# Gates of a delta rule in two parts of eight tiles: the first in the stage before, the second in the rule's second round

### What does this kernel compute?

```python
# x: 4 sequences of 512 tokens, 128 channels; 8 heads of 128
beta = jax.nn.sigmoid(bb)                      # bb, aa: x @ b_w.T, x @ a_w.T, 8 columns each
g = -jnp.exp(A_log) * jax.nn.softplus(aa + dt_bias)
alpha = jnp.exp(g)
def step(S, inp):
    q_t, k_t, v_t, beta_t, alpha_t = inp
    S = S * alpha_t[..., None, None]
    kv = jnp.einsum('bhk,bhkv->bhv', k_t, S)
    S = S + jnp.einsum('bhk,bhv->bhkv', k_t, (v_t - kv) * beta_t[..., None])
    return S, jnp.einsum('bhk,bhkv->bhv', q_t, S)
```

### What does the change do?

The buffers and tensors of the gates outlive both stages. Scores, chain and exponentials work on 8 tiles at a time. Part 0 is computed inside the token mix, around its last sequence; its transpose and rows come at the start of the delta rule. Part 1's scores come at the end of the first round, and its chain, in three pieces, its transpose and its rows in the second. Stores and loads of head 0 go by parts; part 1's rows have semaphores of their own, and rounds 3 and 4 wait for those. The V taps of the first round move to the place that they have in the other rounds.

```diff
 def token_mix(...):                       # TensorE
                     to_tokens(g)
                     if g + 2 < B:
                         receive(g + 2)
+                    if g == B - 1:
+                        pe.wait_ge(join_up.evacuated, 2)
+                        pe.wait_ge(relu_ready, 3)
+                        gates.scores(pe, 0, gate_bank)
                     if g > 0:
                         turn(g - 1)
                                           # ScalarE
-                for g in range(1, B):
-                    join_up.evacuate(act, g, turn_bank)
+                join_up.evacuate(act, 1, turn_bank)
+                gates.strength(act, 0, gate_bank)
+                gates.exponent_of_rates(act)
+                gates.exponent(act)
+                join_up.evacuate(act, 2, turn_bank)
+                gates.decay(act, 0)
+                join_up.evacuate(act, 3, turn_bank)
                                           # VectorE
+                gates.rates(dve)
                 mix(0)
                 for g in range(B):
+                    if g == B - 1:
+                        gates.chain_to_exponent(dve, 0, gate_bank)
                     add(g)
                     if g + 1 < B:
                         mix(g + 1)
+                    if g == B - 1:
+                        gates.chain_to_series(dve)
+                        gates.chain_to_decay(dve, 0)
                     join_up.normalize(dve, g)
+                gates.minus_strength(dve, 0)
...
 class Gates:
+    def make_rows(self, dve, p, bank):
+        v, used = self.nc.vector, slice(0, P // 2)
+        if p == 0:
+            v.memset(self.zeros[:], 0.0).then_inc(self.zeroed, 1)
+            dve.wait_ge(self.zeroed, 1)
+        else:
+            dve.wait_ge(self.stored, 32)
+        dve.wait_ge(self.row_ready, p + 1)
+        v.tensor_copy(self.decay_row[used], bank[used, 0:P]).then_inc(self.row_step, 1)
+        dve.wait_ge(self.row_step, 3 * p + 1)
+        v.tensor_tensor_scan(self.product_row[used], self.decay_row[used], self.zeros[used], 1.0, ALU.mult, ALU.add
+                             ).then_inc(self.row_step, 1)
+        dve.wait_ge(self.row_step, 3 * p + 2)
+        v.memset(self.decay_row[used, 0:1], 0.0).then_inc(self.row_step, 1)
...
 def delta_rule(...):                      # SyncE
-                load(0)
+                for part in range(2):
+                    gates.store(sp, part)
+                    load_rows(0, part)
                                           # TensorE
                     if new: project(new, Q)
-                    if new == FIRST: gates.scores(pe)
...
                     if new: project(new, V)
+                    if new == SECOND:
+                        pe.wait_ge(gates.decay_ready, 1)
+                        gates.turn(pe, 1, o_bank)
                     if old: result(old, 3)
                     if mid: measure(mid, 4)
                     if new: gram(new)
                     if mid: double(mid, 4)
                     if new: project(new, Z)
-                    if new == FIRST: gates.turn(pe)
...
                     if new: transpose_k(new)
+                    if new == FIRST: gates.scores(pe, 1, o_bank)
+
+                gates.turn(pe, 0, chain_bank)
                                           # ScalarE
                     if mid: copy_v(mid)
+                    if new == SECOND: gates.exponent(act)
                     if new: first_tap(new, K)
                     if mid: copy_defect(mid, 2)
...
-                    if new == FIRST: gates.exponent(act)
                     if new: first_tap(new, V)
-                    if new == FIRST: gates.decay(act)
+                    if new == SECOND: gates.decay(act, 1)
                     if mid: copy_defect(mid, 4)
...
                     if new: copy_defect(new, 1)
+                    if new == FIRST: gates.strength(act, 1, o_bank)
                                           # VectorE
+                    if new == FIRST: gates.make_rows(dve, 0, chain_bank)
                     if new and new != FIRST: decays(new)
+                    if new == SECOND: gates.chain_to_exponent(dve, 1, o_bank)
...
                     if new: tap(new, K, 3)
+                    if new == SECOND: gates.chain_to_series(dve)
                     if new: tap(new, Q, 1)
...
                     if new: tap(new, Q, 3)
                     if new == FIRST:
-                        gates.chain(dve)
-                        for back in range(1, TAPS): tap(new, V, back)
                         decays(new)
+                    if new == SECOND: gates.chain_to_decay(dve, 1)
                     if new: first_x(new)
+                    if new == SECOND:
+                        gates.make_rows(dve, 1, o_bank)
+                        gates.minus_strength(dve, 1)
```

More of the change, by code:

```diff
@@ L2668, in __init__ @@
         self.zeros, self.infinite = buf("zeros", [P, P]), buf("infinite", [P, H])
-        self.gate, self.above, self.below, self.u, self.s2, self.series = (
-            buf(n, [P, H, TILES]) for n in ("gate", "above", "below", "u", "s2", "series"))
+        self.gate = [buf(f"gate{p}", [P, H, HALF]) for p in range(2)]
+        self.above, self.below, self.u, self.s2, self.series = (
+            buf(n, [P, H, HALF]) for n in ("above", "below", "u", "s2", "series"))
         self.decay_row, self.product_row = buf("decay_row", [P, P]), buf("product_row", [P, P])
-        self.loaded, self.step = own.sem["loaded"], sem("step")
@@ L2673, in __init__ @@
[L2673 to L2709, removed]
+        self.loaded = own.sem["loaded"]
@@ new lines, in rates_signals, with chain_signals, row_signals @@
+    def rates_signals(self, name):
+        self.rates_ready, self.rates_risen = self.core.sem(f"{name}_rates_ready"), self.core.sem(f"{name}_rates_risen")
+    def chain_signals(self, name):
+        self.ab_ready, self.step, self.u_ready, self.decay_ready, self.beta_ready, self.minus_ready = (
+            self.core.sem(f"{name}_{n}") for n in ("ab_ready", "step", "u_ready", "decay_ready", "beta_ready", "minus_ready"))
+    def row_signals(self, name):
+        self.zeroed, self.row_ready, self.row_step, self.stored = (
+            self.core.sem(f"{name}_{n}") for n in ("zeroed", "row_ready", "row_step", "stored"))
@@ L2763, in delta_rule, with exponent_of_rates, scores @@
-def delta_rule(core, name, own_gates, tail, own):
+    def exponent_of_rates(self, act):
+        rates = self.own.place["a_log"]
+        act.wait_ge(self.rates_ready, 3)
+        self.nc.scalar.activation(rates[:], rates[:], ACT.Exp).then_inc(self.rates_risen, 1)
+    def scores(self, pe, p, bank):
+        pe.wait_ge(self.loaded, self.own.count["loaded"])
+        for t in range(TILES // 2):
+            tick = self.nc.tensor.matmul(bank[:, bass.ts(t, 16)], self.core.xn_chan[:, bass.ts(p * TILES // 2 + t, P)],
+                                         self.own.place["w_ab"][:])
+        tick.then_inc(self.ab_ready, 1)
@@ new lines, in strength, with exponent, decay @@
+    def strength(self, act, p, bank):
+        act.wait_ge(self.step, 1)
+        self.nc.scalar.activation(self.beta[:, :, self.tiles(p)], self.scores_of(bank)[:, 1], ACT.Sigmoid
+                                  ).then_inc(self.beta_ready, 1)
+    def exponent(self, act):
+        act.wait_ge(self.step, 3)
+        self.nc.scalar.activation(self.u[:], self.below[:], ACT.Exp).then_inc(self.u_ready, 1)
+    def decay(self, act, p):
+        act.wait_ge(self.step, self.STEPS)
+        self.nc.scalar.activation(self.gate[p][:], self.gate[p][:], ACT.Exp, scale=-1.0).then_inc(self.decay_ready, 1)
@@ new lines, in _done, with chain_to_exponent @@
+    def _done(self, dve, tick):
+        self.n += 1
+        tick.then_inc(self.step, 1)
+        dve.wait_ge(self.step, self.n)
+    def chain_to_exponent(self, dve, p, bank):
+        v, wide = self.nc.vector, [P, self.HEADS, TILES // 2]
+        gate, above, below = self.gate[p][:], self.above[:], self.below[:]
+        self.n = 0
+        dve.wait_ge(self.ab_ready, 1)
+        self._done(dve, v.tensor_tensor(gate, self.scores_of(bank)[:, 0],
+                                        self.own.place["dt_bias"][:].unsqueeze(2).broadcast_to(wide), ALU.add))
+        self._done(dve, v.tensor_scalar(above, gate, 0.0, None, ALU.max))
+        self._done(dve, v.scalar_tensor_tensor(below, gate, 0.0, above, ALU.min, ALU.subtract))
@@ new lines, in chain_to_decay @@
+    def chain_to_decay(self, dve, p):
+        v, wide = self.nc.vector, [P, self.HEADS, TILES // 2]
+        gate, above, u, s2, series = (x[:] for x in (self.gate[p], self.above, self.u, self.s2, self.series))
+        for k in (11, 9, 7, 5, 3):
+            self._done(dve, v.scalar_tensor_tensor(series, series, 1.0 / k, s2, ALU.add, ALU.mult))
+        self._done(dve, v.scalar_tensor_tensor(series, series, 1.0, u, ALU.add, ALU.mult))
+        self._done(dve, v.scalar_tensor_tensor(series, series, 2.0, above, ALU.mult, ALU.add))
```

(50 more changed lines are left out.)

97 lines of the change are left out of this document (45 added, 52 removed).

### What did one profiled run look like?

One profiled execution on the slowest core, in us unless ns is written; L12 is line 12 of the kernel. 1 busy time (PEld: TensorE's weight loads), 2 busy tenths in 40 slices (PEclk: granted clock), 3 DMA queues, 4 the chain that ended last, 5 costly groups with the idle time before them and its releaser, 6 DMA issues. The chain is left out here.

```text
span 2527.2 us, 43220 instructions
## 1 busy us (share of the span) xinstructions
PE 2333.7 (92%) x14681; PEld 1576.4 (62%) x14681; DVE 1693.7 (67%) x3795; ACT 1354.6 (54%) x3578; POOL 600.7 (24%) x542
## 2 busy tenths in 40 slices
PE   7998998999999997999899985699999999999877
PEld 4555665444455553666466644388888888888744
DVE  3666545577667666987599856467777777776643
ACT  5775222677777775786387724244444444444322
POOL 0000001000000004674376512123323333332300
PEclk9999999899999997999899987799999999999979
DMA  4100000000000000000000000001001001101000
GB/s 134 51 1 1 13 19 7 5 5 4 4 4 4 4 0 1 2 2 1 1 1 1 1 1 1 36 1 40 22 19 40 37 4 40 39 2 40 1 1 17
DMA packets 22763, 38.27 MB, mean 15 GB/s; under 512 B 5632, under 2 KB 15904, under 8 KB 20544
## 3 DMA queue, kind: packets, MB, share of 16 engines
q1 hardware_dynamic: 22592, 36.06, 4.5%
HBM read 34.87 MB, written 1.18 MB: 14 GB/s over the span
## 5 line engine op out<-in xcount | busy, mean ns | idle before, releaser
L810 DVE TENSOR_REDUCE full_neg_max<-psum 128x2 f32<-128x1024 f32 x128 | 156.7, 1225 | 97.7 <-PE psum L653 97.7
L2988 PE MATMUL psum<-delta_inverse,delta_defect 128*128 128x128 f32 x1280 | 178.4, 283 | 3.7 <-ACT delta_defect L3117 3.4
L760 ACT ACTIVATE full_probs<-psum,full_neg_max 128x512 f32<-128x512 f32 x256 | 174.6, 692 | 2.1 <-DVE full_neg_max L810 2.1
L2977 PE MATMUL psum<-delta_system,delta_inverse 128*128 128x128 f32 x1280 | 173.9, 279 | 0.6 <-DVE delta_inverse L3263 0.6
L664 PEld LDWEIGHTS psum<-identity,full_probs 128*128 128x128 f32 x1024 | 112.1, 140 | 96.3 <-issue 92.3
L2977 PEld LDWEIGHTS psum<-delta_system,delta_inverse 128*128 128x128 f32 x1280 | 157.6, 193 | 21.8 <-DVE delta_inverse L3263 19.1
L2988 PEld LDWEIGHTS psum<-delta_inverse,delta_defect 128*128 128x128 f32 x1280 | 156.0, 192 | 16.8 <-ACT delta_defect L3117 16.8
L3263 DVE SCALAR_TENSOR_TENSOR delta_inverse<-delta_inverse,psum 128x512 f32<-128x512 f32 x160 | 109.9, 687 | 73.3 <-PE psum L2988 72.9
L653 PE MATMUL psum<-full_k_chan,full_q_chan 64*128 64x512 f32 x512 | 146.1, 648 | 0.9 <-ACT full_v_tok L727 0.7
L3221 DVE SCALAR_TENSOR_TENSOR delta_kq<-psum,rule_w_conv,delta_kq 128x511 f32<-128x511 f32 (+2 forms) x192 | 139.9, 742 | 2.8 <-ACT delta_kq L3094 2.6
L664 PE MATMUL psum<-identity,full_probs 128*128 128x128 f32 x1024 | 138.0, 278 | 1.3 <-ACT full_probs_t L753 1.3
(11 more groups left out here) (409 smaller groups left out, 5865.2 us busy)
## 6 DMA issues: line engine op xcount, KB each, us to landing
delta_decay<-decay_rows SPq DMA_DIRECT2D x8, 1024.0 KB, 5.7
delta_product<-decay_rows SPq DMA_DIRECT2D x8, 1024.0 KB, 4.6
eight_w<-in_w_experts SPq DMA_DIRECT2D x8, 384.0 KB, 3.1
all_pairs_w_land<-in_w_attn SPq DMA_DIRECT2D x8, 256.0 KB, 2.7
rule_w_in<-in_w_in SPq DMA_DIRECT2D x8, 256.0 KB, 2.6
window_w_qkv<-in_w_qkv_local SPq DMA_DIRECT2D x2, 768.0 KB, 4.4
x_tok<-in_tokens SPq DMA_DIRECT2D x4, 256.0 KB, 3.9
past_weights<-in_w_attn SPq DMA_DIRECT2D x4, 256.0 KB, 4.5
```

Of the source, the lines that this page charges most:

```text
L760: nc.scalar.activation(probs[:, s % P_RING, h, :], score_banks[s % 2][:, h, :], ACT.Exp, bias=neg_max[:, s % STEPS, h:h + 1], accum_out=ro ...
L810: nc.vector.tensor_reduce(neg_max[:, s % STEPS, :], score_banks[s % 2], AX_X, ALU.max, negate=True).then_inc(max_ready, 1)
L2977: tick = nc.tensor.matmul(defect_bank[:, bass.ts(t, P)], x[:, t, :], w[:, t, :])
L2988: tick = nc.tensor.matmul(r_bank[:, bass.ts(t, P)], defect[:, t, :], x[:, t, :])
```

### How long did it take before?

| | us |
|---|---|
| median of 3 runs | 2524.11 |
| lowest, highest | 2521.45, 2525.57 |
| profiled execution | 2528.96 |
| its span | 2527.2 |
| TensorE busy | 2333.7 (92%) |
| VectorE busy | 1693.7 (67%) |
| ScalarE busy | 1354.6 (54%) |
| GpSimd busy | 600.7 (24%) |
| granted TensorE clock, mean | 0.956 |

### What did the forecast say?

The prediction took the first round as bound by a chain of waits, not TensorE, and the second by a tight loop. Terms: -18.5 + 4 + 12 = -2.5 us, so about 2521.5 us, range 2514 to 2530 us.

### What happened to the run time?

About level: a run takes 0.18% more time than it did.

The change makes the kernel a little slower. The median of 20 runs is 2530.87 us (2525.48 to 2535.39), against 2525.46 us (2521.45 to 2532.11) of 20 runs of the kernel before: a ratio of 1.0018, 95% interval 1.0011 to 1.0026, which is 2.8 to 6.6 us. A later set of ten gave 2532.01 us against 2526.53 us, ratio 1.0021 (1.0008 to 1.0034).

What follows compares the result with a forecast made beforehand.

Steps and rivals of the forecast that it cites:

- Removed: 18.5 us in the first round: First round: with rows made at the stage's start, the decay scan starts about 18.5 us earlier, counted from that start.
- Added to the mix: 4 us: Token mix's close: scores delay the last sequence, fifteen dependent operations precede its normalisation; the stage ends about 4 us later.
- Added to the second round: 12 us: Second round, a tight loop: scores, ScalarE's delay, series, chain's end, transpose, rows and a table load add about 12 us.
- 1.7 of the 12 us: Half the scores at full clock, placed ahead of the second doubling: 6.84 / 4 = 1.7 us.
- the terms ahead of it, 3, 1.5 and 4.5 us: Second round: ScalarE's tap and defect copy delayed 3 us; series 1.5; chain's end, exponential, transpose, rows delay first step 4.5.
- 1 us for a table load: Second round: a Silu table load in the open, 1 us.
- the one that the prediction read as the exponential's: Second round: an Exp table load of 1.28 us ahead of ScalarE's first tap and defect copy, within about 3 us.
- The way to the other side: TensorE's low clock lasts into the second round, 8 us more, about 2530 us; slower by over 0.2%: chance 0.16.

### Why was the prediction wrong?

The prediction said 2521.5 us, 2.5 us faster, as the sum of 18.5 us removed from the first round, 4 us added to the mix and 12 us added to the second round. The kernel got about 5 us slower, 2530.87 us. The marks used below are the decay scans, one at the head of each round's triangular system; part 0 is tiles 0 to 7, part 1 tiles 8 to 15.

**The main cause.** The change takes the gate chain out of a place that waited anyway and puts half of it into the second round, where nearly all of it is in the open: the stretch from the second scan to the third took 22.05 us before and 33.0 to 35.8 us in all seven profiles with part 1's work in it, and with part 1's gate work left out it was 22.05 us again and the kernel took 2512.89 us. The first round and the mix together give back only 12.3 to 15.3 us by the first scan. Set against each other these are near zero: the changed kernel's first profile (2525.48 us), with the full clock through most of the rest of the first round, reached the third scan 2.7 us sooner than one profile of the kernel before and 1.9 us later than the other. The rest is TensorE's clock. In the one profiled execution that took a time like the changed kernel's median, 2530.62 us, it stayed at its low level from 1625 to 1641 us, from the first transposes behind the first scan nearly to the second scan, a stretch into which the change also puts part 1's scores (3.43 us at that clock, 1.86 at the full one); that makes it 20.60 us instead of 15.46. That kernel differed from the changed one in storing and loading part 1's rows early, so that this is also what happens in the unedited kernel is argued and not shown. What supports it: with idle matmuls in TensorE's gaps the changed kernel took 2525.28 us, 5.6 us less.

Up to the third scan the sum of the stretches gives the slowdown. The kernel before, profiled at 2527.25 us (median of that set 2527.19), against the execution at 2530.62 us: to the first scan 47.19 to 34.90, -12.3; from first to second 14.43 to 20.60, +6.2, of which 5.1 are the clock's (20.60 against 15.46) and 1.0 the work's; from second to third 22.05 to 34.11, +12.1; together +5.9 us, where the medians give 5.4 and 5.5 us and the ratio of 1.0018 gives 4.5. That these lie so near each other is in part luck: the two whole executions differ by 3.4 us only, as the kernel before had taken 2.5 us more ahead of the mix's first product, a stretch that varied from 1586.3 to 1588.9 us over all profiles whatever the kernel. The first pair of profiles, 2528.96 and 2525.48 us, gives -15.3, -0.5 and +13.1, together -2.7 us, on the other side of zero.

**Removed: 18.5 us in the first round.** Right for the profile from which it was read: the 3.5 us by which the mix got longer set aside, the scan came 18.8 us sooner. But that execution had a granted clock of 0.55 over most of the first round and lay 3.5 us above its median. Against the second profile of the kernel before, with the first scan at 47.19 us, it is 15.7 us. This is the first step that failed: the baseline was one slow execution, and 2528.96 us beside a median of 2524.11 us said so at the time.

**Added to the mix: 4 us.** Measured 3.5 us, from the mix's first product to the rule's first tap: 26.40 us before, 29.87 after. With part 0's work left out of the mix the first scan came 3.9 us sooner.

**Added to the second round: 12 us.** Close in sum, but short: 1.7 of the 12 us were part 1's scores, which the change puts ahead of the second scan, so 10.3 us stand against the 12.1 to 13.1 us by which the stretch from second to third scan grew. The parts that were named are there. The scores took 1.86 us. The second doubling waited 3.96 us for ScalarE's copy instead of 0.68. The first step of the system waited 3.98 us for TensorE instead of 1.49, and came 19.86 us behind the second scan instead of 9.77, 10.1 us later where the terms ahead of it, 3, 1.5 and 4.5 us, give 9. From there to the third scan it is 3.0 us more, where the prediction had 1 us for a table load: VectorE makes the rows ahead of the next update, and TensorE waits 2.39 us for that. Each of the table loads took 1.28 us; the one that the prediction read as the exponential's is the sigmoid's, of the same length. The Trainium skill, page "ScalarE: Activation LUTs", section "What ACT_TABLE_LOAD costs", gives about 1283 ns for one whatever the table; the trace agrees.

**The way to the other side.** The prediction named TensorE's low clock reaching into the second round, for 8 us more and about 2530 us, and gave slower 16 in 100. The mechanism is near to what was seen; it reaches through the rest of the first round rather than into the second, and costs 5.1 us there. That the time came so close is in part luck: 8 us for 5.1, and 18.5 us removed for 15.7, are errors of opposite sign. The second step that failed is the weight given to it: the sum took the clock of the changed kernel as that of one trace of the old one, a term of nothing where 5.1 us were measured, while the change replaced one long idle stretch by several short ones. With idle matmuls in those gaps the changed kernel took 2525.28 us, 5.6 us less; the kernel before gained 2.8 us in the same way (2526.08 to 2523.26 us).

**What stays open.** No profile caught an unedited changed kernel near its median; its two profiled executions were the fastest of 20 and of 10. Leaving the filled kernels aside, three profiled executions stood at or near the median of a kernel made from the changed one: the one with part 1's rows early and the one without part 1's work had the low clock in the first round, and the one without part 0's work (2523.90 us) did not. Filling the second round's gaps alone left the median at 2530.40 us, and moving ScalarE's part later left it at 2532.41 us although the profiled stretch was 2.3 us shorter; both profiles were among the shortest of their sets. How the clock then divides its loss between the two rounds was not measured.

### What carries over to other kernels?

Compare a profiled execution's own time with the median before adding up its rows: here one was 3.5 us above its median and the other 5.4 us below, and together they turned the sign. Work that is moved out of a long wait must land in another wait; in a tight loop of short dependent steps on several engines, half of the gate chain cost 12 to 13 us. And where a change cuts TensorE's idle time into short gaps, take the matmuls behind each at either clock, and let the range hold both.

### What was not expected of the hardware?

The clock can stay low under load. In the execution at 2530.62 us TensorE was busy from 1613.4 to 1617.2 us at a granted clock of 0.50, and the clock rose to 1.00 in the window from 1617 to 1618 us. It stayed there through pauses, fell inside a gap of 3.23 us (0.67 from 1624 to 1625 us), and then stood at 0.50 for the 15 us from 1625 us, although TensorE was busy 4.53, 4.54 and 5.00 us of each 5. The rows give a window and its length, then busy time and count of TensorE, its weight loads, VectorE, ScalarE and GpSimd, then granted clock, DMA share and GB/s:

```profile
1620.00:1625.00 5.00, 1.82 (x14) 1.44 (x13) 2.93 (x7) 0.50 (x1) 1.26 (x1) 0.93 0.70 221
1625.00:1630.00 5.00, 4.53 (x20) 4.23 (x20) 3.40 (x6) 0.18 (x1) 1.27 (x1) 0.50 0.39 139
1630.00:1635.00 5.00, 4.54 (x22) 4.54 (x22) 0.93 (x2) 3.43 (x7) 0.00 (x0) 0.50 0.00 0
1635.00:1640.00 5.00, 5.00 (x24) 4.78 (x25) 0.00 (x0) 1.43 (x2) 0.00 (x0) 0.50 0.00 0
```

In the changed kernel's first profile the same matmuls, after a gap of 2.12 us, were at full clock again from 1630 us. The kernel before shows the like with not one instruction changed: its first profile (2528.96 us) held 0.50 here, its second (2527.25 us) had 0.84 from 1615 to 1620 us.

```profile
1615.00:1620.00 5.00, 5.00 (x25) 4.96 (x24) 3.85 (x6) 0.69 (x1) 0.00 (x0) 0.50 0.00 0
1620.00:1625.00 5.00, 5.00 (x18) 3.97 (x19) 2.46 (x7) 1.00 (x2) 0.00 (x0) 0.50 0.01 3
```

The Trainium skill, page "TensorE: Matmul & The Clock Gate", section "The HAM clock gate", says that the moment of the rise depends on where the activity falls against a count that runs on by itself, and so varies from run to run; that two executions of one kernel differ agrees with it.

The times of the changed kernel fall into two groups, 2525.5 to 2527.2 us (5 of 20) and 2529.4 to 2535.4 us (15 of 20); in the second set of ten they are 2525.60 us and 2530.50 to 2536.17 us. Without part 1's work five runs lay within 3.3 us.
